# A one-row subtraction product becomes a full 128-row pass padded with zeros

**Trace summary.** How to read it: one execution, slowest core, us unless ns; L and a number is a source line. 1 busy time by engine, 2 the same in 40 slices (tenths; PEclk the granted TensorE clock), 3 DMA queues, 4 the chain that set the end, 5 groups by cost and what they waited for, 6 DMA issues and landing times. The chain is left out here.

```text
span 4136.7 us, 39834 instructions
## 1 busy us (share of the span) xinstructions
PE 3551.8 (86%) x13360; PEld 1989.1 (48%) x13360; DVE 2737.8 (66%) x2366; ACT 1412.0 (34%) x1487; POOL 1490.3 (36%) x616
## 2 busy tenths in 40 slices
PE   5889889889889889889889888799999789477776
PEld 2434434434434434434434433577776578255555
DVE  2875876775775776776686683577777642556766
ACT  1342352352352352352352352222222121244443
POOL 0352353353353353253263263233333300123334
PEclk8999999999999999999999999899999999689988
DMA  2101101101101101200200300100000020200000
GB/s 80 42 1 47 47 1 42 52 1 41 52 1 41 52 1 34 59 1 19 74 1 7 75 1 10 42 20 30 30 20 20 21 86 1 107 21 31 30 30 31
DMA packets 41372, 134.79 MB, mean 33 GB/s; under 512 B 8544, under 2 KB 9568, under 8 KB 40928
## 3 DMA queue, kind: packets, MB, share of 16 engines
q1 hardware_dynamic: 39008, 124.01, 10.2%
q0 software_dynamic: 2176, 8.39, 0.5%
HBM read 48.21 MB, written 33.55 MB: 20 GB/s over the span
## 5 line engine op out<-in xcount | busy, mean ns | idle before, releaser
L474 POOL TENSOR_TENSOR l_sums<-l_sums,l_probs 128x1024 f32<-128x1024 f32 x296 | 796.0, 2689 | 411.8 <-ACT l_probs L548 399.0
L973 DVE TENSOR_REDUCE l_mcol<-l_slot 128x1 f32<-128x1024 f32 x640 | 764.0, 1218 | 256.3 <-PE l_slot L679 248.7
L679 PE MATMUL l_slot<-l_stack 96*128 96x512 f32 (+2 forms) x2304 | 773.4, 457 | 185.8 <-ACT l_probs L548 95.6
L548 ACT ACTIVATE l_probs<-l_slot 128x1024 f32<-128x1024 f32 x640 | 635.7, 1025 | 743.4 <-PE l_slot L679 350.4
L679 PEld LDWEIGHTS l_slot<-l_stack 96*128 96x128 f32 (+2 forms) x2304 | 412.8, 199 | 637.6 <-ACT l_probs L548 229.8
L474 POOL TENSOR_TENSOR l_sums<-l_probs 128x1024 f32<-128x1024 f32 x56 | 139.4, 2490 | 608.4 <-ACT l_probs L548 596.7
L987 DVE TENSOR_TENSOR l_sums<-l_sums,l_probs 128x1024 f32<-128x1024 f32 x184 | 293.4, 1595 | 1.0
L774 PE MATMUL l_out<-l_probs,l_v 128*32 128x512 f32 x2048 | 291.8, 647 | 0.0
L811 PE MATMUL l_out<-l_probs,l_v 128*128 128x512 f32 x512 | 263.0, 640 | 21.4 <-ACT l_probs L548 21.4
L802 PE MATMUL l_slot<-l_stack 128*128 128x512 f32 x768 | 271.8, 462 | 0.0
L2097 POOL TENSOR_TENSOR l_sum<-l_sum,l_probs 128x1024 f32<-128x1024 f32 x48 | 120.9, 2519 | 212.9 <-ACT l_probs_hi L2156 212.9
(11 more groups left out here) (267 smaller groups left out, 6107.5 us busy)
## 6 DMA issues: line engine op xcount, KB each, us to landing
l_stack<-l_probs SPq DMA_DIRECT2D x384, 128.0 KB, 2.7
l_x<-x SPq DMA_DIRECT2D x32, 1024.0 KB, 5.0
l_combined<-x SPq DMA_DIRECT2D x8, 1024.0 KB, 6.2
x<-l_qm_km SPq DMA_DIRECT2D x8, 1024.0 KB, 4.1
x<-l_res SPq DMA_DIRECT2D x8, 1024.0 KB, 4.0
x<-l_x SPq DMA_DIRECT2D x8, 1024.0 KB, 4.0
out<-l_res POOLq DMA_DIRECT2D x8, 1024.0 KB, 4.5
l_w<-w SPq DMA_DIRECT2D x1, 2256.0 KB, 8.6
```

The source lines that it names most:

```text
L474: pool.tensor_tensor(dst, dst if t > 1 else pr[:, tile_at[hd, 0] % RING], pr[:, tile_at[hd, t] % RING], ALU.add)\
L548: act.activation(pr[:, e % RING], slots.tile(f"s_{hd}_{t}")[:], ACT.Exp, scale=scale).then_inc(exped.sem, 1)
L679: mm = pe.matmul(out, l, r[:, h * HALF:(h + 1) * HALF], start=i == 0, stop=i == len(left) - 1)
L973: dve.tensor_reduce(mcol[:, i, t:t + 1], slots.tile(job)[:], AX.X, ALU.max).then_inc(slots.free_sem(job), 1)
```

**Starting point.**

- median of the runs: 4137.44 us (4137.1 to 4138.99)
- span of the profiled execution: 4136.7 us
- PE (TensorE matmul) busy: 3551.8 us, 86%
- DVE (VectorE) busy: 2737.8 us, 66%
- POOL (GpSimd) busy: 1490.3 us, 36%
- ACT (ScalarE) busy: 1412.0 us, 34%
- L803 and L1348, the one-row passes: 256 and 128 instructions

**Computes.**

```
# layer one (L0): beside 8 small heads of 32 channels, two big heads of 128 channels
for (wqm, wkm, wvm) in ((wq0, wk0, wv0), (wq1, wk1, wv1)):
    qm = msh @ wqm.T;  km = enc @ wkm.T;  vm = enc @ wvm.T
    sc = einsum('bqd,bkd->bqk', qm, km) / sqrt(128)
    parts.append(einsum('bqk,bkd->bqd', softmax(sc), vm))
# layer two (L1): one head of 256 channels
s = einsum over channels of q and k, scaled by 256 ** -0.5
out = wp applied to (softmax(s) applied to v), plus bp and x
```

**Patch.** The left side becomes a 128x128 tile whose first row is one and whose other rows are zero, and the right side a 128x1024 tile whose first row holds the negated maxima. In layer two, and for the first big head of layer one, the other rows of the right side are zero. For the second big head the right side is a slot of `stack[1]`: its rows 97 to 127 are zero, row 96 is set to zero as well before the first image and later holds a head's maxima, and the rows below hold the queries of a small head, which meet zeros on the left. GpSimd sets these tiles once, at the start of each layer, and TensorE's first work (in layer two ScalarE's as well) waits for it.

```
@@ layer one
-        ones_row = sb("ones_row", [1, P], F32R)
+        first_row = sb("first_row", [P, P], F32R)
-        neg_max = [sb("neg_max", [1, N], F32R)[:], stack[1][0:1, 0, 0]]
+        shift = [sb("shift", [P, N], F32R)[:], stack[1][:, 0, 0]]
-                    dst = neg_max[bigs.index(hd)]
+                    dst = shift[bigs.index(hd)][0:1]
-            pool.memset(ones_row[:].bitcast(F32), 1.0).then_inc(set_up.sem, 1)
+            pool.memset(first_row[:].bitcast(F32), 0.0).then_inc(set_up.sem, 1)
             pool.wait_ge(set_up.sem, 2)
+            pool.memset(first_row[0:1].bitcast(F32), 1.0).then_inc(set_up.sem, 1)
+            pool.wait_ge(set_up.sem, 3)
+            pool.memset(shift[0].bitcast(F32), 0.0).then_inc(set_up.sem, 1)
+            pool.wait_ge(set_up.sem, 4)
+            pool.memset(shift[1][ONES_ROW:P].bitcast(F32), 0.0).then_inc(set_up.sem, 1)
+            pool.wait_ge(set_up.sem, 5)
...
-                    mm = pe.matmul(out, ones_row[:], neg_max[b][:, cols], start=False, stop=True)
+                    mm = pe.matmul(out, first_row[:], shift[b][:, cols], start=False, stop=True)
...
-            pe.wait_ge(set_up.sem, 3)
+            pe.wait_ge(set_up.sem, 6)
@@ layer two
-        negm = sb("neg_max", [1, N], F32R)
+        shift = sb("shift", [P, N], F32R)
-        ones_row = sb("ones_row", [1, P], F32R)
+        first_row = sb("first_row", [P, P], F32R)
-            pool.memset(ones_row[:].bitcast(F32), 1.0).then_inc(set_up.sem, 1)
+            pool.memset(first_row[:].bitcast(F32), 0.0).then_inc(set_up.sem, 1)
             pool.wait_ge(set_up.sem, 2)
+            pool.memset(first_row[0:1].bitcast(F32), 1.0).then_inc(set_up.sem, 1)
+            pool.memset(shift[:].bitcast(F32), 0.0).then_inc(set_up.sem, 1)
...
-                act.activation(negm[:], slots.tile("mrow")[0:1], ACT.Copy, scale=-1.0).then_inc(slots.free_sem("mrow"), 1)
+                act.activation(shift[0:1], slots.tile("mrow")[0:1], ACT.Copy, scale=-1.0).then_inc(slots.free_sem("mrow"), 1)
...
-                    mm = pe.matmul(out, ones_row[:], negm[:, h * HALF:(h + 1) * HALF], start=False, stop=True)
+                    mm = pe.matmul(out, first_row[:], shift[:, h * HALF:(h + 1) * HALF], start=False, stop=True)
...
-            pe.wait_ge(set_up.sem, 2)
+            pe.wait_ge(set_up.sem, 5)
```

More of the change, by code:

```diff
@@ L442, in _ @@
             pool.wait_ge(set_up.sem, 1)
-            pool.memset(ones_row[:].bitcast(F32), 1.0).then_inc(set_up.sem, 1)
+            pool.memset(first_row[:].bitcast(F32), 0.0).then_inc(set_up.sem, 1)
             pool.wait_ge(set_up.sem, 2)
+            pool.memset(first_row[0:1].bitcast(F32), 1.0).then_inc(set_up.sem, 1)
[4 more added lines that the diff above has]
+            pool.wait_ge(set_up.sem, 5)
             pool.memset(stack[1][ONES_ROW:ONES_ROW + 1, 1].bitcast(F32), 1.0).then_inc(set_up.sem, 1)
-            pool.wait_ge(set_up.sem, 3)
+            pool.wait_ge(set_up.sem, 6)
             pool.memset(minus_half[:], -0.5).then_inc(set_up.sem, 1)
-            pool.wait_ge(set_up.sem, 4)
+            pool.wait_ge(set_up.sem, 7)
             def rstd(i, n):
@@ L1281, in _ @@
             act.wait_ge(w_in.sem, 48)
+            act.wait_ge(set_up.sem, 5)
             act.activation(whi[:, 0:2], wraw[:, 0:2], ACT.Copy).then_inc(w_hi_set.sem, 1)
```

**Estimate beforehand.** The prediction took TensorE to bound the kernel where the change acts, so distances between its starts count. Its terms, 95 + 20 - 8 - 2 = 105 us saved, led to 4032 us, range 4015 to 4062 us.

**After the run.** Run time went down by 2.4%.

The kernel after takes 4037.85 us (4036.13 to 4049.99) against 4138.22 us for the kernel before in the same job: a ratio of 0.9762, 95% interval 0.9749 to 0.9775, or 100 us less. The profiled spans are 4036.3 and 4136.7 us.

A forecast was written before the change was run, and what follows sets the result against it.

The forecast's parts named there:

- That the two sides of a short pass cost time, and zero rows don't: Layer one's big heads: padding the one-row pass to a full pass takes four passes from 1.31 to 0.94 us a half.
- That a weight load is what lies bare: Around the one-row pass on TensorE: neither its own load nor the next full load is hidden under the pass before.
- Layer one, size of the gain: 95 us: Layer one's big heads: 0.37 us saved a half, for 256 halves, 95 us.
- Layer one, what is given back: 5 to 10 us: Layer one: TensorE's 3.03 us wait behind the next image's norm lengthens by 0.75 to 1.5 us in 7 images.
- Layer two: 20 us, less 2 for a tile or two per image that wait for VectorE: Layer two: 0.32 us saved a tile, 20 us for 64 tiles; first tiles' VectorE waits take back about 2 us.
- That the added memsets cost nothing: Setting the padded tiles: the added memsets lie under the weights' loading.
- The rival that the padded pass costs as much and lowers the clock: TensorE: operands or banks cause the gaps, clock falls a hundredth, about 4145 us; chance of over 0.2% slower 0.02.

**Why the prediction was right, and which sizes were off.**

The main cause of the measured 100 us: a TensorE pass over at most 64 rows, set between passes over 128 rows, does not get its weights loaded under the pass before it, nor are the next pass's weights loaded under it. Padding the pass beyond 64 rows ends that. The number that shows it: with the subtracting pass cut to 64 rows the kernel took 4134.3 us, as before, and with 65 rows 4032.4 us. With 64 rows the load and the pass start together (first start 316.4 us for both); with 65 rows the load starts at 312.7 us and the pass at 312.9.

Below, a half is one half of a tile: three score passes and the subtraction. A step is all that TensorE does for one tile, from the start of one values' product to the start of the next.

- **That the two sides of a short pass cost time, and zero rows don't.** Right. The three score passes and the subtraction took 1.31 us a half before and 0.92 us after. The cost goes with the change between short and full passes: with the two one-row passes of a tile put side by side the kernel took 4093.5 us, 46 us less than before, with no row added. The Trainium skill says in "TensorEngine Tiling (Array Packing)", Key Properties, that changing the tiling mode drains TensorE. The Trainium skill lists in "TensorEngine Tiling (Array Packing)", Tiling Modes, modes of 64 rows and of 32 rows beside the full 128. The step between 64 rows (4134.3 us) and 65 rows (4032.4 us), and none between 65 and 96 (4031.1 us), agrees with such a boundary; no run here shows the mode itself.
- **That a weight load is what lies bare.** Right as far as the trace goes: before, the one-row pass and its weight load first start at the same time, 316.0 us; after, the load starts at 311.9 us and the pass at 312.2. Two bare loads of 0.18 us come near the 0.38 us that a short pass costs; how much of it is waiting of another kind, the runs don't separate. The Trainium skill says in "TensorE: Matmul & The Clock Gate", LDWEIGHTS, that a load's time goes with its columns and not with its rows. For the load alone the traces agree, 181 ns for one row and 188 ns for 128; what the short pass cost lay in what its load couldn't overlap.
- **Layer one, size of the gain: 95 us.** Nearly right. A step of the big heads went from 4.34 to 3.57 us, 0.77 us; over 128 tiles that is 99 us. The four passes of a half take 0.92 us, not the predicted 0.94.
- **Layer one, what is given back: 5 to 10 us.** The prediction took this off because TensorE already waits for the exponential behind the next image's norm. This term was mis-sized, at half of what it is. TensorE's first pass of layer two starts 81.9 us earlier, so 99 - 82 = 17 us were given back, 2.4 us for each of the seven images that have a next one. The wait itself came out as predicted: it grew from about 3.05 to 4.39 us an image, inside the 0.75 to 1.5 us, and from 21.4 to 30.8 us in all, 9.4 us. What the prediction left out is the clock. After the longer wait TensorE runs at the lower level for longer, as this timeline of the second image after shows, where the passes take 0.63 us until 601.4:

```profile
596.13 3.79 PE L818 MATMUL l_out<-l_probs,l_v 128*128 128x512 f32 x4 [4.39 <-ACT l_probs L555]
598.92 2.27 PE L809 MATMUL l_slot<-l_stack 128*128 128x512 f32 x3
600.99 0.63 PE L810 MATMUL l_slot<-l_shift,l_first_row 128*128 128x512 f32 x1
...
602.35 0.39 PE L810 MATMUL l_slot<-l_shift,l_first_row 128*128 128x512 f32 x1
```

The table of stretches gives the granted clock (columns: stretch, its length, then busy us and count of PE, PEld, DVE, ACT, POOL, then the clock, DMA share, GB/s). After:

```profile
596.00:598.90 2.90, 2.77 (x4) 1.23 (x5) 2.87 (x5) 0.99 (x2) 2.43 (x2) 0.50 0.00 0
598.90:601.40 2.50, 2.50 (x6) 1.63 (x5) 0.64 (x5) 0.00 (x0) 0.99 (x1) 0.50 0.00 0
601.40:602.60 1.20, 1.20 (x6) 0.96 (x5) 0.00 (x0) 0.00 (x0) 0.00 (x0) 0.78 0.00 0
```

Before, at the same place:

```profile
609.00:611.00 2.00, 2.00 (x3) 0.97 (x4) 1.97 (x4) 0.84 (x1) 1.92 (x1) 0.52 0.00 0
611.00:613.30 2.30, 2.30 (x6) 0.86 (x5) 1.39 (x6) 0.00 (x0) 1.50 (x2) 0.67 0.00 0
613.30:615.00 1.70, 1.70 (x6) 0.83 (x5) 0.00 (x0) 0.00 (x0) 0.00 (x0) 1.00 0.00 0
```

  Half clock (1.2 GHz) lasted until into the second stretch before and into the third after. So the step that begins there, which should have lost 0.77 us, grew from 6.03 us (608.98 to 615.01) to 6.45 us (596.13 to 602.58). In the seven images this step took 6.01 to 6.06 us before; after, it took 6.41 to 6.62 us in five and 5.35 and 5.06 us in two. Against 6.04 - 0.77 = 5.27 us that makes 6 us in all, and with the 9.4 us of waits 15 of the 17 us. With the norm moved one tile later on ScalarE the kernel took 4024.8 us, about 13 us less than the padded kernel's 4037.9 in another job, but 6 us less than the 4031.1 us of the 96-row kernel in the same job. The gain was held up there, though most of that wait only moved on: the waits at the two places fell by 24.9 us and grew by 18.6 us.
- **Layer two: 20 us, less 2 for a tile or two per image that wait for VectorE.** Nearly right in sum, off in both parts. A step went from 6.40 to 6.02 us, 0.38 us, so 24 us over 64 tiles; but TensorE's wait for VectorE's low part of the probabilities grew from 19.0 to 27.0 us, 8 us where 2 were expected. It is a wait that the shorter steps uncover: VectorE's work per tile didn't get shorter. 15.7 us were left.
- **That the added memsets cost nothing.** Right: TensorE's first pass of layer two waits 20.74 us for the constants' transfer, against 20.69 before, and the first pass of the kernel waits 13.94 us for a transfer, against 14.15 before.
- **The rival that the padded pass costs as much and lowers the clock** fell: 64 rows and 65 rows use the same operands and banks, and are 102 us apart. The mean granted clock over the span is 0.935 against 0.938 before, and the steps behind the wait are one place where the difference shows. That rival's 4145 us rests on 720 us for the two stages; by the steps they take 128 x 4.34 + 64 x 6.40 = 965 us, so a hundredth of the clock would have cost 10 us and not 7.

The sum was 95 + 20 - 8 - 2 = 105 us; measured by the terms it is 99 + 24 - 17 - 8 = 98 us, and 100 us by the spans, and the measured 4037.85 us lies within the predicted 4015 to 4062. That the sum came within 6 us of the forecast is in part luck: the gain of the steps was put 8 us too low and what is given back 15 us too low.

**What to carry to other kernels.**

Look for short passes (few rows) that stand between full ones in a stage where TensorE sets the pace. Compare the distances between starts, not the durations: in this kernel each trip to a one-row pass and back cost 0.38 us. Padding the pass with zeros to 65 rows or more removed it; putting two short passes side by side removed one trip of two. When steps get shorter, look first at the places where TensorE already waits, since they grow by what is saved ahead of them and may bring a stretch at half clock.

**What the runs showed of the hardware that was not expected.**

- The cost is a step, not a slope: 1, 32 and 64 rows gave 4138, 4137 and 4134 us, and 65, 96 and 128 rows 4032, 4031 and 4038 us. The ratios of the last three to the kernel before are 0.9746, 0.9739 and 0.9762, with overlapping intervals.
- Two one-row passes in a row stand 0.33 us apart, with the same left side, where two full passes stand 0.23 us apart. That is no property of short passes: the full score pass behind a one-row pass also stands 0.33 us ahead of the next. Both are passes whose weights were not loaded ahead.

```profile
2524.21 0.50 PE L802 MATMUL l_slot<-l_stack 128*128 128x512 f32 x1
2524.54 0.62 PE L802 MATMUL l_slot<-l_stack 128*128 128x512 f32 x2
```

- Behind a wait of 4.39 us instead of 3.04 the stretch at half clock was about twice as long in the image shown. In two of the seven images after, the next step took 5.35 and 5.06 us instead of 6.4 to 6.6, with the same wait, so its length is not set by the wait alone; what else sets it stays open.
